# A graph network with attention on one core: GpSimd's program written out, indirect DMAs reading row numbers in place

### What does this kernel compute?

```python
def _sage_conv(x, src, dst, Wl, bl, Wr):
    msg = x[src]
    summed = jax.ops.segment_sum(msg, dst, num_segments=N_NODES)
    cnt = jax.ops.segment_sum(jnp.ones((src.shape[0],), x.dtype), dst, num_segments=N_NODES)
    mean = summed / jnp.maximum(cnt, 1.0)[:, None]
    return mean @ Wl.T + bl + x @ Wr.T
...
    q = (x @ Wq).reshape(n, H, HD)[src]
    k = (x @ Wk).reshape(n, H, HD)[dst]
    v_nodes = (x @ Wv).reshape(n, EH, HD)
    v = v_nodes[dst]
    attn = jnp.einsum('ehd,ehd->eh', q, (k + ek) * scale) @ W_exp
    ex = jnp.exp(attn - segment_max(attn, src)[src])
    out_e = (ex / segment_sum(ex, src)[src])[:, :, None] * (v + ev)
    agg = jax.ops.segment_sum(out_e, src, num_segments=n)
    out = (v_nodes - agg).reshape(n, EH * HD) @ W_out
...
    x = _layernorm(x + _L0_gnn_ref(x, edge_index, ...))
    x = _layernorm(x + _L1_gnn_ref(x, edge_attr, ...))
```

### What does the change do?

GpSimd's program has no loop: every chunk of every stage is written out, with constants as its waits. The copies, their tiles and their two signals are gone, and with them the waits for the slots of four chunks; each indirect DMA takes its row numbers from a column of `col_i` or `lookup`. GpSimd's increments of `held_pool` go as well. Ahead of `mean1` and `mean2` it waits for the whole look-up of `mean0`, where the copies waited for the part that they needed. The other engines' programs stay.

```diff
@@ -145,6 +128,14 @@
                 f(At(phase, j, u + lead))
     for s in range(whole * U, count):
         single(s)
+
+
+def unrolled(phase, stages, count):
+
+    for s in range(-max(lead for lead, _ in stages), count):
+        for lead, f in stages:
+            if 0 <= s + lead < count:
+                f(At(phase, (s + lead) // U, (s + lead) % U, s + lead == count - 1))
 
 
 def take(ap, start, n):
@@ -276,10 +267,6 @@
         assert xn_used[0] <= U * CH
 
         GX = sb("GX", [P, U, TPC, D])
-        idx_a = sb("idx_a", [P, U, TPC], I32)
-        idx_b = sb("idx_b", [P, U, TPC], I32)
-        idx_c = sb("idx_c", [P, U, TPC], I32)
-        idx_d = sb("idx_d", [P, U, TPC], I32)
         flag = sb("flag", [P, 4, CH], BF16)
         h0, h1, h2 = (sb(f"h{i}", [P, 2, CH]) for i in range(3))
         seg = sb("seg", [P, 2, CH])
@@ -335,7 +322,7 @@
 
         CONST = 10
         go = sem("go")
-        held = {e: sem(f"held_{e}") for e in ("sp", "pool", "dve")}
+        held = {e: sem(f"held_{e}") for e in ("sp", "dve")}
         pool_const = sem("pool_const")
         keys_loaded = sem("keys_loaded")
         w_loaded = sem("w_loaded")
@@ -383,9 +370,6 @@
         NORM = [("dense", NN), ("dst", NC), ("attend", NN)]
         DST, ATT, REST = [("dst", NC)], [("attend", NC)], [("rest", NC)]
         ATT2, ATT3 = [("attend", 2 * NC)], [("attend", 3 * NC)]
-        POOLED = [*MEANS, ("dst", NC)]
-        idx_ready = signal("idx_ready", U, 1, POOLED + ATT)
-        put_ready = signal("put_ready", U, 1, DST + REST)
         gathered = signal("gathered", U, 64, MEANS + DST + ATT, 0)
         m_turned = signal("m_turned", 2, 1, MEANS)
         m_h = signal("m_h", 2, 1, MEANS)
@@ -654,115 +638,71 @@
                                pattern=[[P, P]], channel_multiplier=1).then_inc(pool_const, 1)
             pool.wait_ge(pool_const, CONST)
 
-            def stage(c, signal_, *copies):
-
-
-                first, count = c.slot(U), BLOCK if not isinstance(c.j, int) else min(BLOCK, NC - c.index())
-                for to, cols in copies:
-                    last = pool.tensor_copy(to[:, first:first + BLOCK, :].rearrange("p c t -> p (c t)"),
-                                            take_cols(cols, c.index() * TPC, BLOCK * TPC))
-                last.then_inc(signal_.of(c), count)
-
-            def block_of(f):
-
-                return lambda c: f(c) if c.u % BLOCK == 0 else None
-
-            def gather(buf, table, idx, c, sig):
+            def gather(buf, table, cols, c, sig):
                 for t in range(TPC):
+                    at = c.index() * TPC + t
                     pool.indirect_dma_start(buf[:, c.slot(U), t, :], None, table,
-                                            bass.IndirectOffsetOnAxis(ap=idx[:, c.slot(U), t:t + 1], axis=0)).then_inc(sig.of(c), 16)
+                                            bass.IndirectOffsetOnAxis(ap=cols[:, at:at + 1], axis=0)).then_inc(sig.of(c), 16)
 
 
             pool.wait_ge(value_kept, 1)
 
-            def mean_stage(c):
-                end = c.ahead(BLOCK - 1)
-                pool.wait_ge(m_turned.of(end), m_turned.after(end, U))
-                if c.phase == "mean1":
-                    more = BLOCK - 1 if not isinstance(c.j, int) else min(BLOCK, NC - c.index()) - 1
-                    pool.wait_ge(look_done.of(c), look_done.after(At("mean0", c.j, c.u + more)))
-                stage(c, idx_ready, (idx_a, col_i[:, V_SRC_A, :] if c.phase == "mean0" else lookup[:, :]))
-
             def mean_gather(c):
-                pool.wait_ge(idx_ready.of(c), idx_ready.after(c))
                 pool.wait_ge(m_turned.of(c), m_turned.after(c, U))
-                hold(pool, "pool")
-                gather(GX, x if c.phase == "mean0" else prod_table[int(c.phase[-1]) - 1], idx_a, c, gathered)
+                if c.phase == "mean0":
+                    gather(GX, x, col_i[:, V_SRC_A, :], c, gathered)
+                else:
+                    gather(GX, prod_table[int(c.phase[-1]) - 1], lookup, c, gathered)
 
             for i in range(3):
                 if i:
                     m_stored.end(pool, f"mean{i - 1}")
                     pool.wait_ge(zero_out, 16 * 6)
-                run(pool, f"mean{i}", [(1, block_of(mean_stage)), (0, mean_gather)], NC)
-
-
-            def dst_stage(c):
-                end = c.ahead(BLOCK - 1)
-                pool.wait_ge(t_done.of(end), t_done.after(end, U))
-                hold(pool, "pool")
-                stage(c, idx_ready, (idx_a, col_i[:, V_DST_A, :]))
+                    look_done.end(pool, "mean0")
+                unrolled(f"mean{i}", [(0, mean_gather)], NC)
+
 
             def dst_gather(c):
-                pool.wait_ge(idx_ready.of(c), idx_ready.after(c))
                 pool.wait_ge(added.of(c), added.after(c, U))
-                hold(pool, "pool")
-                gather(GX, x, idx_a, c, gathered)
-
-            def put_stage(c):
-                stage(c, put_ready, (idx_b, col_i[:, V_PUT_A if c.phase == "dst" else V_PUT_B, :]))
+                gather(GX, x, col_i[:, V_DST_A, :], c, gathered)
 
             def put(c):
-                pool.wait_ge(put_ready.of(c), put_ready.after(c))
                 if c.phase == "dst":
-                    if isinstance(c.j, int) and c.index() == 0:
+                    if c.index() == 0:
                         x_out.end(pool, "dense")
                     pool.wait_ge(n_done.of(c), n_done.after(c))
-                    table, rows = xp, normed[:, c.slot(4), :, :]
+                    table, rows, cols = xp, normed[:, c.slot(4), :, :], col_i[:, V_PUT_A, :]
                 else:
                     pool.wait_ge(x_in.of(c), x_in.after(c))
-                    table, rows = out, XN[:, c.slot(U), :, :]
-                hold(pool, "pool")
+                    table, rows, cols = out, XN[:, c.slot(U), :, :], col_i[:, V_PUT_B, :]
                 for t in range(TPC):
-                    pool.indirect_dma_start(table,
-                                            bass.IndirectOffsetOnAxis(ap=idx_b[:, c.slot(U), t:t + 1], axis=0),
+                    at = c.index() * TPC + t
+                    pool.indirect_dma_start(table, bass.IndirectOffsetOnAxis(ap=cols[:, at:at + 1], axis=0),
                                             rows[:, t, :], None,
                                             bounds_check=N - 1, oob_is_err=False).then_inc(put_done.of(c), 16)
 
             def settle(c):
                 pool.wait_ge(put_done.of(c), put_done.after(c))
-                hold(pool, "pool")
                 pool.sem_inc(put_free.of(c), 1)
 
             m_turned.end(pool, "mean2")
-            run(pool, "dst", [(8, block_of(dst_stage)), (7, dst_gather), (2, block_of(put_stage)), (1, put),
-                              (0, settle)], NC)
+            unrolled("dst", [(7, dst_gather), (1, put), (0, settle)], NC)
             put_done.end(pool, "dst")
             look_done.end(pool, "dst")
 
 
-            def rows_used(c):
-
+            def att_gather(c):
                 item = c.item(3, 2)
                 pool.wait_ge(a_turned.of(item), a_turned.after(item, 3 * U))
-
-            def att_stage(c):
-                rows_used(c.ahead(BLOCK - 1))
-                hold(pool, "pool")
-                stage(c, idx_ready, (idx_c, col_i[:, V_SRC_B, :]), (idx_a, col_i[:, V_ID_B, :]), (idx_d, lookup))
-
-            def att_gather(c):
-                pool.wait_ge(idx_ready.of(c), idx_ready.after(c))
-                rows_used(c)
-                hold(pool, "pool")
-                gather(GX, ea, idx_a, c, ea_got)
-                gather(GP, xp, idx_c, c, gathered)
-                gather(GD, xp, idx_d, c, dst_got)
-
-            run(pool, "attend", [(7, block_of(att_stage)), (6, att_gather)], NC)
+                gather(GX, ea, col_i[:, V_ID_B, :], c, ea_got)
+                gather(GP, xp, col_i[:, V_SRC_B, :], c, gathered)
+                gather(GD, xp, lookup, c, dst_got)
+
+            unrolled("attend", [(6, att_gather)], NC)
 
 
             x_out.end(pool, "attend")
-            run(pool, "rest", [(4, block_of(put_stage)), (3, put), (0, settle)], NC)
+            unrolled("rest", [(3, put), (0, settle)], NC)
             put_done.end(pool, "rest")
 
         @block.tensor
```

More of the change, by code:

```diff
@@ L31 @@
 U = 8
-BLOCK = 4
 MARKS = 8
```

### What did one profiled run look like?

How to read it: one execution, slowest core, us unless ns; L and a number is a source line. 1 busy time by engine, 2 the same in 40 slices (tenths; PEclk the granted TensorE clock), 3 DMA queues, 4 the chain that set the end, 5 groups by cost and what they waited for, 6 DMA issues and landing times.

```text
span 2641.2 us, 42521 instructions
## 1 busy us (share of the span) xinstructions
PE 1787.9 (68%) x9906; PEld 1270.0 (48%) x9906; DVE 1719.1 (65%) x5656; ACT 1142.2 (43%) x2655; POOL 1778.3 (67%) x1895
## 2 busy tenths in 40 slices
PE   4755667988879889676777663888788788770000
PEld 2335665656656656455555453555555555540000
DVE  7777886878767778565555533888788788871000
ACT  7951112545445545132222222776666666640000
POOL 0047775676657666467777777777777777776776
PEclk7558989999999999788888885999999999985555
DMA  0025666899989998544444613455545445433321
GB/s 20 1 65 145 166 158 137 187 175 187 182 173 184 202 176 182 152 139 122 129 134 133 171 59 106 145 158 155 145 139 151 144 147 153 148 95 106 93 92 51
DMA packets 366865, 357.05 MB, mean 135 GB/s; under 512 B 46547, under 2 KB 288862, under 8 KB 366722
## 3 DMA queue, kind: packets, MB, share of 16 engines
q1 hardware_dynamic: 310274, 246.46, 30.9%
q0 software_dynamic: 56448, 109.10, 22.9%
HBM read 232.89 MB, written 129.11 MB: 137 GB/s over the span
## 4 chain that ended last, share of the span: by engine, by line
POOL 23%; issue 21%; DVE 20%; PE 15%; DMA 9%; ACT 8%; DVEq 1%; SPq 1%; POOLq 1%; ACTq 0%
POOL hsrc L672 9%; POOL GX L672 8%; POOL out_dram L726 4%; DVE stats L1347 4%; PE bank L849 4%; DMA GX<-in_x_dram,idx_a 2%; PE bank L923 2%; PE bank L771 2%; PE bank L853 2%; ACT normed L1017 2%; DVE prod L1392 2%; DMA XN<-in_x_dram 2%; ACT hsrc L1062 2%; ACT normed L1018 2%; DVE res L1339 2%
## 5 line engine op out<-in xcount | busy, mean ns | idle before, releaser
L672 POOL DMA_INDIRECT GX<-mean_product,idx_a x392 | 416.2, 1062 | 125.4 <-issue 113.8
L672 POOL DMA_INDIRECT GX<-in_x_dram,idx_a x392 | 378.9, 967 | 117.8 <-issue 109.1
L849 PE MATMUL bank<-h,wt 128*128 128x512 f32 x588 | 328.2, 670 | 1.2 <-ACT h L1036 0.9
L1047 ACT ACTIVATE logv<-mv,eps 128x4 f32<-128x4 f32 x245 | 72.3, 295 | 518.7 <-DVE mv L1352 518.6
L726 POOL DMA_INDIRECT x_prime<-normed,idx_b x196 | 198.5, 1013 | 88.0 <-issue 81.7
L726 POOL DMA_INDIRECT out_dram<-XN,idx_b x196 | 193.1, 985 | 74.7 <-issue 63.4
L672 POOL DMA_INDIRECT hsrc<-x_prime,idx_d x196 | 190.3, 971 | 59.7 <-issue 59.7
L672 POOL DMA_INDIRECT GX<-in_edge_attr_dram,idx_a x196 | 189.3, 966 | 58.6 <-issue 54.1
L672 POOL DMA_INDIRECT hsrc<-x_prime,idx_c x196 | 186.3, 951 | 59.7 <-issue 59.7
L1385 DVE TENSOR_TENSOR_SCAN seg<-flag,seg,hsrc 128x512 f32<-128x512 bf16 x98 | 126.1, 1286 | 115.5 <-ACT hsrc L1062 73.4
L869 PEld LDWEIGHTS bank<-wt,h 128*128 128x128 f32 x1176 | 153.0, 194 | 49.8 <-issue 47.4
(11 more groups left out here) (222 smaller groups left out, 4584.2 us busy)
## 6 DMA issues: line engine op xcount, KB each, us to landing
mean_product<-prod SPq DMA_DIRECT2D x147, 256.0 KB, 4.0
hsrc<-mean_product SPq DMA_DIRECT2D x147, 256.0 KB, 4.3
XN<-in_x_dram SPq DMA_DIRECT2D x98, 256.0 KB, 6.4
x_prime<-normed SPq DMA_DIRECT2D x98, 256.0 KB
XN<-x_prime SPq DMA_DIRECT2D x98, 256.0 KB, 4.5
out_dram<-normed SPq DMA_DIRECT2D x98, 256.0 KB
flag<-same_dst_row SPq DMA_DIRECT2D x147, 128.0 KB, 5.5
XN<-low_row SPq DMA_DIRECT2D x98, 128.0 KB
```

The lines of the kernel that those rows point to most:

```text
L672: pool.indirect_dma_start(buf[:, c.slot(U), t, :], None, table, bass.IndirectOffsetOnAxis(ap=idx[:, c.slot(U), t:t + 1], axis=0)).then_inc ...
L849: last = pe.matmul(psum[:, :], wt[:, T_R[i], :], before[:, c.slot(2), :], start=True, stop=not dst_phase)
L1047: act.activation(logv[:, s, :], mv[:, s, :, 1], ACT.Ln, bias=eps[:, 0:1]).then_inc(n_log.of(c), 1)
```

### How long did it take before?

| | us |
|---|---|
| time, median of 3 | 2637.8 |
| span of the profiled execution | 2641.2 |
| busy: TensorE, VectorE, ScalarE, GpSimd | 1787.9, 1719.1, 1142.2, 1778.3 |
| GpSimd's gathers and scatters, busy in all | 416.2 + 378.9 + 198.5 + 193.1 + 190.3 + 189.3 + 186.3 = 1752.6 |
| GpSimd's copies of row numbers, busy in all | 8.4 + 6.1 + 5.4 + 2.9 + 2.4 = 25.2 |

### Faster or slower?

Change in run time: +0.77%.

The kernel after takes 2653.2 us (median of 6 runs, 2651.2 to 2658.9), the kernel before 2637.7 us; the ratio is 1.0077, with a 95% interval of 1.0055 to 1.0099. It is slower, by 0.8%.

A forecast was written before the change was run, and what follows sets the result against it. GpSimd was taken to set the pace in four of its six stages; removing copies saves 4.3 us (attention), 1 (last scatter), 2 (destination), 1 plus about 4 (first mean), 12 us in sum, giving 2627 us, range 2613 to 2638.

The forecast's parts named there:

- The step that failed: Second and third mean stage: gain nothing; GpSimd waits up to 14 us at a copy, but the waits' chain avoids the gathers.
- The late start: Second mean stage: starts after the last look-up, 438.6 us instead of 427.4; that should be absorbed, since GpSimd soon idles there.
- The gains: Attention, last scatter, destination and first mean stage: without copies, and without one stall, 12 us less in sum.
- The gap of 0.30 us: Attention and last scatter: the 0.30 us between successive indirect DMAs belongs to the indirect DMA and stays.
- The first mean stage's gathers: First mean stage: 1 us from copies, about 4 us from a lost stall, a 3.65 us wait with what followed.
- The destination stage: Destination stage: 26 copy points at 0.07 us each go, 2 us gained.
- the attention: Attention: 13 copy points, three copies each, at 0.33 us per point go, 4.3 us gained.
- The last scatter: Last scatter: 13 copy points at 0.07 us each go, 1 us gained.
- The way to a slower kernel that was named: Late start not absorbed, straight-line program fetched while DMA engines are full: 11 us plus about as much, 2648 us; slower 0.10.

### Why was the prediction wrong?

Predicted: 2627 us, faster. Measured: 2653.2 us, 0.8% slower.

**The main cause.** In the second and third mean stage the copy of row numbers waited until the slots of four chunks were free. That wait held GpSimd's gathers about 5 chunks ahead of VectorE's scan, which goes over each chunk once. Without it they run about 9 ahead, and they get there in a jam of the DMA engines, a stretch of some 50 us in which loads land late, at the cost of the loads that all the other engines wait for: in 30 us of it the gathers took 75.4% of the DMA engines' time. With the wait alone put back into the kernel after, and neither a copy nor a loop, the time fell from 1.0077 to 0.9978 of the kernel before, 26 us by the ratios. With the change made in these two stages alone, the kernel before became 34 us slower. With six slots for the gathers instead of eight in these stages the time was that of the kernel before (ratio 1.0002, interval 0.9985 to 1.0020).

**How a jam goes.** Between 500 and 530 us of the kernel after, the DMA engines are full (share 1.01) but move 119 GB/s, and TensorE is busy for 15.24 of the 30 us. The gathers take 75.4% of the engines' time for 1.46 MB, and all loads and stores of SyncE together 25.6% for 2.06 MB; in the next 30 us, with 18 gathers issued instead of 23, the two take 50.1% and 49.4% for 1.27 and 5.02 MB. A load of a chunk's flags takes 17.19 us to land, a store takes SyncE 7.45 us to issue, and VectorE's scans, about 5.8 us apart elsewhere, come 10.5, 14.0 and 13.6 us apart. GpSimd issues a gather every 1.25 us throughout, until its ring of 8 chunks is full.

The lateness builds up while GpSimd issues without a pause: from 440 us on, in stretches of 30 us with 24, 23 and 23 gathers, the dense half's loads took 8.7, 21.7 and 28.9 us to land (medians of 5, 3 and 2 loads), and 6.8 in the next, when the full ring made GpSimd wait. In the kernel before, which issued 18, 16 and 21 gathers in the first three of these stretches, they took 5.6, 3.9 and 9.2 us.

The chunks that GpSimd fetched early are paid back at the stage's end, where nothing can use the time: the gathers of the second mean stage end 18 us earlier than before (720.7 against 738.8 us), the DMA share falls to 0.52 behind them, and the stage's last scan is 8.5 us later.

By the Trainium skill (DMA: Bandwidth & Descriptors, "Queues, rings and completion order") each DMA engine takes turns, packet by packet, between the queues that have work for it; the trace agrees in so far as the gathers' share of the engines' time rose to 75.4% while GpSimd kept its queue filled and fell to 50.1% when it had to wait, but no run here shows the turns themselves. By the Trainium skill (Perfetto Trace Analysis, "DMA Instruction — SWDGE (GPSIMD)") the record of a GpSimd DMA ends when its descriptors are written, not when its data has moved; the trace agrees, as 19 of the 21 gathers issued between 500 and 527 us still show 0.94 or 0.95 us each.

**The step that failed.** The prediction said that the second and third mean stage gain nothing, because GpSimd waits there up to 14 us at a copy and the chain of waits runs through the dense half. Both observations hold. The conclusion, that the waits could go without any effect, does not: each mean stage became 15 us longer from its first scan to its last (287.0 to 301.8, and 286.3 to 301.3 us). An idle engine's wait was taken for slack, and was the limit on its demand for a resource with no room left: in the kernel before, the DMA share lay at 0.89 or more in 17 of the 21 stretches of 30 us from 440 to 1070 us.

**The late start.** The prediction said that the second mean stage's later start, behind the whole look-up that yields the row numbers, would be absorbed, since GpSimd soon idles there. It was not. With the early start alone put back the ratio was 1.0025 instead of 1.0077, 14 us less. It acts by the same mechanism: the gathers then start at 419.9 us instead of 434.6 and fill their slots before the loads press. The steps from scan to scan then take 19.7 us in all above 5.8 us each, instead of 33.2, while in the third mean stage that sum stays at 34.0. The two shares, 26 and 14 us, overlap in the second mean stage and are not to be added. With both put back, on another chip, the ratio was 0.9943, 35 us less than 1.0077; whether the early start adds anything to the block wait stays open.

**The gains.** These came, and were larger than the 12 us forecast, 18.6 in the profiles. The gap of 0.30 us between indirect DMAs stayed, as said. The first mean stage's gathers took 245.5 us instead of 251.4 from first to last (5.9, forecast 5). The destination stage took 537.0 instead of 542.1 (5.1, forecast 2), and the attention 741.5 instead of 748.9 (7.4, forecast 4.3). The last scatter took 269.1 instead of 269.3 (0.2, forecast 1). With the wait for four slots put back the kernel was 0.22% faster than before, and with the early start as well 0.57%, on another chip, so at least a part of the gain can be had.

**The way to a slower kernel that was named.** It gave 2648 us, near the time, from a late start and from fetching a straight-line program. The first half of it happened, through the gathers' lead and not as a plain delay. The second did not: with the program still written out and the block wait put back, the kernel was faster than before. That the number came near is luck: the removed wait, the larger part of the loss, is not in it.

Why the gathers take so much of the DMA engines' time in a jam, and what fixes the moment at which one starts, stays open; the kernels have two in nearly every one of these stages, also the one before. TensorE's granted clock averaged 0.72 of full speed in the jam from 500 to 530 us, between its levels of 1.2 and 2.4 GHz, and 1.00 in the 30 us before it; TensorE waited 17.5 us for the dense half's loads between 495 and 535 us. What the slower clock adds to the loss was not separated.

### What carries over to other kernels?

A wait on an engine that is off the critical path may be what holds back its demand on a shared resource; before such a wait is removed, look whether the DMA share of that stage has room, and if not, keep the limit on the lead as a wait of its own. Prefetch depth is filled at somebody's expense: fill it before the other loads start, or cap it. DMA engines that fall idle at the end of a stage in which they were full before (a share of 0.52 here) can be a sign that something was prefetched too early.

### What did the runs show of the hardware that was not expected?

DMA engines with a share of 1.01 moved 119 GB/s in one stretch of 30 us and 210 GB/s in the next, at a share of 0.99; a full share alone says little of what arrives. What differed is who had the engines: per byte the gathers took about four times the engine time of SyncE's loads and stores in both stretches (an estimate: 75.4% for 1.46 MB beside 25.6% for 2.06, then 50.1% for 1.27 beside 49.4% for 5.02), and 1.7 times over the whole run (23.7% for 109.10 MB beside 30.8% for 246.46). In the first stretch the issue of a direct DMA on SyncE, with a median of 0.35 us between 550 and 600 us, took up to 7.45 us, while GpSimd went on issuing indirect ones every 1.25 us.
